# Values' product in three fp32r passes, with the casts and chunks around it in a new order

## The chip, the cores and the metric

One core of a Trainium2 chip (trn2) runs the kernel, in one launch. The metric is the time of the execution on the device in microseconds; lower is better. Engines are called TensorE (PE in the rows; PEld is its weight load), DVE (VectorE), ACT (ScalarE), POOL (GpSimd) and SyncE (SP).

## What is computed

Four graph layers are applied to 128 nodes with 512 features, each as x = x + layer(relu(layernorm(x))). There are 2048 edges. Only the first layer and the start of the second matter here:

```python
def _L0_gnn_ref(x, edge_index, edge_attr, Wk, Wq, Wv, Ek, Eq, Ev, ...):
    s = sigmoid((edge_attr - idx_bias) * idx_mult)
    w = concatenate([s, 1.0 - s], axis=-1)
    rk, rq, rv = w @ Ek, w @ Eq, w @ Ev
    k, q, v = x @ Wk, x @ Wq, x @ Wv
    A = 2.0 * (q @ k.T)
    A = A.at[src, dst].add(sum(q[src] * rk, -1) + sum(k[dst] * rq, -1))
    A = softmax(A / sqrt(512), axis=-1)
    M = A @ v
    return M + segment_sum(A[src, dst][:, None] * rv, src)
```

The second layer is a relational graph convolution, twice: edges have one of 8 types, each type mixes 4 bases of 512x512, and a further 512x512 matrix (loop) and a bias are applied to the node itself. The third is a low-rank layer, the fourth a normalised aggregation with a 512x512 matrix.

## The kernel before

Everything is resident: the 128 nodes are the partitions, and each 512x512 matrix is one tile of 128 x 4 x 512 (four chunks of 128 rows of the matrix), loaded by SyncE in the order head, x, wkq, rows, wv, then w0_0 to w0_4 (loop and bases of the first convolution), and later w1_0 to w1_4, into slots that earlier tiles leave. There is no loop over tiles and no scheduler. Each engine has its list of instructions written out by hand, with semaphores between them, so the order in the code is the order on the engine.

Sums over edges are matmuls with one-hot rows. The edges come in 16 chunks of 128. For each chunk DVE writes pair_oh (128x512, pair_rows(c)), which says the source and the upper part of the target. type_sums(c) on TensorE multiplies it with type_n (type and lower part of the target, scaled with the edge's norm in a high and a low part): four fp32r matmuls of 128x512 a chunk, into ps_t0 and ps_t1. The rows type_n are made by ACT from DVE's type_oh for chunks 1 to 7 (weighted(c), two activations each) and by DVE for chunks 0 and 8 to 15 (weighted_rows(c), two instructions each). They lie in a ring of six, released by t_used. gate_sums(c) does the same with the gates into ps_g.

A product that must be nearly fp32 is done in one of two ways. One is a plain fp32 matmul. The other is three fp32r matmuls: both operands are split into a high part (the value rounded to fp32r, a cast on ACT) and a low part (value minus high part, a subtraction on DVE), and high x high, high x low and low x high are summed in PSUM. The convolutions' matrices are split in halves of a tile: high_half on ACT (high0(k, i) for w0_k, high1 for w1_k; 128x1024 each), low_half on DVE (low0, low1), which writes the low part over the tile itself. The values' product h_t x wv is a plain fp32 one, in ps_b.

Around the first layer the lists read as follows.

- TensorE: gate sums, type_sums(3), the sums over gates (s_done), the values' product (L768, v_done), bias_rows(0) (a matmul of 2 rows, L774), type_sums(4), the transpositions of the probabilities (L779) and of the mass rows (L781), type_sums(5), the message product in four matmuls (L785 to L792, m_done), type_sums(6) to (11), the turn of h1 (L698), the rest of the type sums in two halves, the loop product and the mixes (L811 to L818), the aggregation, the bases (L849 to L863), with the transposition of norm_t (L875) ahead of the last basis.
- ACT: weighted(3), rows_hi (the rows with the low ones masked, L360), high0(0, 0), high0(0, 1), weighted(4), the gates' copy, high0(1, 0), the sums' copy (L368), weighted(5), weighted(6), the exponential (L373), weighted(7), high0(1, 1), v_hi (L378), mass_t and the high part of prob_t, high0(2, 0), high0(2, 1), the statistics and h1 and its high part (L390, L393), three more w0 casts, the high part of h1 turned (L401), high0(4, 1), the copies of ps_t (L404, L406), the adjacency's high parts (L414), g_hl's high parts (L420), the high parts of w1_0 and w1_1, adj_t and norm_t (L426, L427).
- DVE: pair_rows to chunk 15, type_rows to chunk 7, rows_hl (the low part of the rows, in place, L553), then after the sums bias_s and the row maximum (L558 to L563), weighted_rows(8), the masses (L566 to L575), weighted_rows(9), v_lo (L578), the low part of prob_t (L580), weighted_rows(10), low0(0, 0), x1 and its statistics (L586 to L596), weighted_rows(11) to (15), low0(0, 1), and the low parts of h1t, h1, w0 and g_hl.
- SyncE: after the loads of the first wave it waits for kq_done and v_done to load w1_0 and w1_1, and for loop0_used and bases0_used for the rest.

Of the kernel before, what the change touches and what calls it, by code (L numbers as in the profile page):

```python
# [5 lines left out]
ALU = mybir.AluOpType  # L6
ACT = mybir.ActivationFunctionType
F32 = mybir.dt.float32
# [4 lines left out]
P = 128  # L13
# [39 lines left out]
def gnn_stack(nc: bass.Bass, x_d, head_d, biases_d, rows_d, wkq_d, wv_d, conv_d, u_d, vt_d, w3_d, out_d):  # L53
    with ExitStack() as ctx:
        def sb(name, shape, dt=F32):
            return ctx.enter_context(nc.sbuf_tensor(name, shape, dt))
# [7 lines left out]
        def flat(a):  # L64
            return a.rearrange("p c n -> p (c n)")
# [20 lines left out]
        def at(name, shape, dt, offset):  # L86
            return nc.alloc_sbuf_tensor_at(name, shape, dt, offset=base + offset)

        def tile(name, slot, dt=F32):
# [24 lines left out]
        h1_hl = at("h1_hl", [P, 2, D], F32R, KEYS)  # L114
        u_w = sb("u_w", [P, DC, RANK])
# [5 lines left out]
        rows_hi = at("rows_hi", [SPLIT_ROWS, D], F32R, TILE * 11)  # L121
# [76 lines left out]
            kq_done kq_taken kq_turned kq_t_ready qk_done v_done v_hi v_lo  # L198
# [107 lines left out]
        def _(act):  # L306
# [15 lines left out]
            def high0(k, i):  # L322
                high_half(w0[k], w0_hi[k], ld_conv[k], S["w0_hi"], i)

            def high1(k, i):
                high_half(w1[k], w1_hi[k], ld_conv[5 + k], S["w1_hi"], i)
# [34 lines left out]
            high0(0, 0)  # L361
            high0(0, 1)
# [3 lines left out]
            high0(1, 0)  # L366
# [9 lines left out]
            high0(1, 1)  # L376
# [6 lines left out]
            high0(2, 0)  # L383
            high0(2, 1)
# [11 lines left out]
            high0(3, 0)  # L396
            high0(3, 1)
            high0(4, 0)
# [3 lines left out]
            high0(4, 1)  # L402
# [3 lines left out]
            act.copy(t_sb[:, 1, :], ps_t1[:]).then_inc(S["t1_taken"], 1)  # L406

# [10 lines left out]
            for c in range(DC):  # L418
                act.wait_ge(S["agg0_done"], c + 1)
                act.copy(flat(g_hl[:, 0, c, :, :]), agg_banks[c][:]).then_inc(S["g0_hi"], 1)  # L420
            high1(0, 0)
# [47 lines left out]
        def _(dve):  # L469
# [16 lines left out]
            def weighted_rows(c):  # L486
                if c >= NORM_RING:
                    dve.wait_ge(S["t_used"], c - NORM_RING + 1)
                for j in range(2):
                    dve.tensor_scalar(type_n[:, c % NORM_RING, j, :], iota[:, 0:2 * P], keys[:, 2, c:c + 1], norm_hl[:, j, c:c + 1],  # L490
                                      ALU.is_equal, ALU.mult).then_inc(S["type_n_rows_v"], 1)
# [60 lines left out]
            dve.wait_ge(S["rows_masked"], 1)  # L552
            dve.tensor_tensor(rows_hl[:], rows[:], rows_hi[:].bitcast(F32), ALU.subtract).then_inc(S["rows_split"], 1)  # L553
# [21 lines left out]
            dve.tensor_tensor(mass_hl[:, 1, :], gate_mass[:], mass_hl[:, 0, :], ALU.subtract).then_inc(S["mass_rows"], 1)  # L575
            weighted_rows(9)
# [109 lines left out]
        def _(pe):  # L686
# [30 lines left out]
            def type_sums(c):  # L717
                pe.wait_ge(S["pair_rows"], c + 1)
                type_half(c, 0)
                type_half(c, 1).then_inc(S["t_used"], 1)  # L720
# [45 lines left out]
            pe.wait_ge(S["ld_wv"], 16)  # L766
            for c in range(DC):
                last = pe.matmul(ps_b[:], h_t[:, c, :], wv[:, c, :], start=(c == 0), stop=(c == DC - 1))  # L768
            last.then_inc(S["v_done"], 1)

            def bias_rows(k):
                pe.wait_ge(S["rows_split"], 1)
                at_rows = slice(ROW_OF_BIAS[k], ROW_OF_BIAS[k] + 2)
                pe.matmul(conv_acc[k][:], ones_r[at_rows, :], rows_hl[at_rows, :], start=True, stop=False)  # L774

            bias_rows(0)
            type_sums(4)
            pe.wait_ge(S["prob_ready"], 1)
# [3 lines left out]
            type_sums(5)  # L782
# [10 lines left out]
            for c in range(6, GROUPED):  # L793
                type_sums(c)
# [178 lines left out]
```

## Time and profile before

| | us |
|---|---|
| timed runs | 90.7, 91.4, 91.75 (median 91.4) |
| profiled execution, its own time | 90.93 |
| its span, first to last instruction | 89.1 |
| TensorE busy | 84.8 |
| DVE busy | 63.2 |
| ACT busy | 53.3 |

The granted TensorE clock was 1.00 of full speed (2.4 GHz) in the whole span. A row of a timeline has the start in the span and the length of a group of instructions; where instructions of an engine follow each other closely, the next starts up to a tenth before the printed end of the one ahead, so a duration on the path is the distance from start to start. The chain's pieces are without overlap.

### The profile page before, as it was taken

To read this page: it belongs to the slowest core of one execution; us is meant where nothing else is said; L and a number is where in the kernel's file an instruction comes from. 1 tells how busy PE (TensorE), PEld (TensorE's weight loads), DVE (VectorE), ACT (ScalarE), POOL (GpSimd) and SP (SyncE) were. 2 spreads that over 40 slices of the span, in tenths; PEclk is the share of its full clock that TensorE was granted. 3 is DMA by queue.
4 is the path that set the end of the run, shared out by engine and by line. 5 is a ranking of instruction groups with operands and counts; after the bars stand their busy time and mean duration, and the time that the engine had idled before them with its cause. 6 is when DMAs were issued, how large, how long until landed. Compare 5 with 4: busy or idle time off the path is not lost.

```text
span 89.1 us, 1195 instructions
## 1 busy us (share of the span) xinstructions
PE 84.8 (95%) x392; PEld 63.7 (71%) x392; DVE 63.2 (71%) x150; ACT 53.3 (60%) x106; POOL 8.0 (9%) x29
## 2 busy tenths in 40 slices
PE   5999999999999999999999999999999999999970
PEld 3684579774468888898888886688888875676830
DVE  0696999918799895979999999389996017054050
ACT  4589797789989599927798560399700006305200
POOL 6868000000000000000000000510000000000000
PEclk9999999999999999999999999999999999999999
DMA  1799999999999920000770089990000000000003
GB/s 36 264 331 273 382 405 385 390 387 384 342 267 385 356 97 4 0 0 0 203 275 0 28 293 369 368 354 0 0 0 0 7 0 0 0 0 0 0 0 118
DMA packets 8468, 14.94 MB, mean 168 GB/s; under 512 B 1036, under 2 KB 1548, under 8 KB 8463
## 3 DMA queue, kind: packets, MB, share of 16 engines
q1 hardware_dynamic: 8317, 14.74, 47.8%
q10 hardware_dynamic: 146, 0.13, 0.5%
q8 instruction: 3, 0.05, 0.2%
q14 instruction: 2, 0.02, 0.0%
HBM read 14.61 MB, written 0.26 MB: 167 GB/s over the span
## 4 chain that ended last, share of the span: by engine, by line
PE 93%; DVE 2%; issue 1%; ACT 0%; DVEq 0%
PE ps_t L713 17%; PE ps_o L689 5%; PE ps_g L727 4%; PE ps_b L768 4%; PE ps_a L739 4%; PE ps_s L919 2%; PE ps_o L862 2%; PE ps_o L861 2%; PE ps_s L689 2%; PE ps_a L849 2%; PE ps_o L863 2%; PE ps_a L850 2%; PE ps_a L862 2%; PE ps_a L863 2%; PE ps_o L854 2%; PE ps_a L854 2%
## 5 line engine op out<-in xcount | busy, mean ns | idle before, releaser
L496 DVE TENSOR_TENSOR w_lo<-w,w_hi 128x1024 fp32r<-128x1024 f32 x20 | 23.3, 1216 | 0.0
L320 ACT CAST w_hi<-w 128x1024 fp32r<-128x1024 f32 x20 | 19.9, 1061 | 0.6 <-DMA w<-in_conv 0.6
L713 PE MATMUL ps_t<-pair_oh,type_n 128*128 128x512 f32 x64 | 16.9, 407 | 0.0
L713 PEld LDWEIGHTS ps_t<-pair_oh,type_n 128*128 128x128 f32 x64 | 11.7, 188 | 3.0 <-issue 0.5
L478 DVE TENSOR_SCALAR pair_oh<-iota,keys 128x512 fp32r<-128x512 f32 x16 | 6.7, 478 | 0.0
L451 ACT ACTIVATE r<-r,neg_mean 128x256 f32<-128x256 f32 x1 | 0.5, 509 | 10.1 <-DVE neg_mean L654 10.1
L314 ACT ACTIVATE type_n<-type_oh,norm_hl 128x256 fp32r<-128x256 f32 x14 | 6.2, 500 | 0.4 <-DVE type_oh L483 0.4
L490 DVE TENSOR_SCALAR type_n<-iota,keys,norm_hl 128x256 fp32r<-128x256 f32 x18 | 6.2, 405 | 0.0
L303 POOL TENSOR_TENSOR r<-h_hl 128x256 f32<-128x256 f32 x2 | 1.4, 739 | 48.0 <-DVE h_hl L635 48.0
L689 PE MATMUL ps_o<-zeros 128*128 128x256 bf16 x20 | 4.4, 418 | 1.1 <-DVE zeros L507 1.1
L689 PEld LDWEIGHTS ps_o<-zeros 128*128 128x128 bf16 x20 | 2.9, 148 | 2.2 <-DVE zeros L507 1.1
L664 DVE SCALAR_TENSOR_TENSOR r<-ps_a,x 128x512 f32<-128x512 f32 x1 | 0.7, 692 | 5.0 <-PE ps_a L813 5.0
L727 PE MATMUL ps_g<-pair_oh,gate_oh 128*96 128x512 f32 x16 | 4.1, 400 | 0.0
L768 PE MATMUL ps_b<-wv,r 128*128 128x512 f32 x8 | 3.6, 596 | 0.0
L739 PE MATMUL ps_a<-wkq,r 128*128 128x512 f32 x8 | 3.6, 593 | 0.0
L861 PE MATMUL ps_o<-w_hi,g_hl 128*128 128x512 f32 x8 | 3.3, 414 | 0.0
L727 PEld LDWEIGHTS ps_g<-pair_oh,gate_oh 128*96 128x96 f32 x16 | 2.5, 162 | 1.0
L849 PE MATMUL ps_a<-w_hi,g_hl 128*128 128x512 f32 x8 | 3.2, 402 | 0.0
L862 PE MATMUL ps_o<-w_lo,g_hl 128*128 128x512 f32 x8 | 3.2, 394 | 0.0
L850 PE MATMUL ps_a<-w_lo,g_hl 128*128 128x512 f32 x8 | 3.1, 390 | 0.0
L863 PE MATMUL ps_o<-w_hi,g_hl 128*128 128x512 f32 x8 | 3.1, 390 | 0.0
L861 PE MATMUL ps_a<-w_hi,g_hl 128*128 128x512 f32 x8 | 3.1, 389 | 0.0
(287 smaller groups left out, 180.1 us busy)
## 6 DMA issues: line engine op xcount, KB each, us to landing
w<-in_conv SPq DMA_DIRECT2D x10, 1024.0 KB, 11.5
wkq<-in_wkq SPq DMA_DIRECT2D x4, 256.0 KB, 3.9
wv<-in_wv SPq DMA_DIRECT2D x1, 1024.0 KB, 7.7
w<-in_w SPq DMA_DIRECT2D x1, 1024.0 KB, 7.9
bias<-in_biases SPq DMA_DIRECT2D x1, 256.0 KB, 8.5
out<-h SPq DMA_DIRECT2D x2, 128.0 KB, 1.7
rows<-in_rows SPq DMA_DIRECT2D x1, 132.0 KB
r<-in_x ACTq DMA_DIRECT2D x1, 128.0 KB, 2.4
```

Source lines behind the costliest of these rows:

```text
L314: act.activation(type_n[:, c % NORM_RING, j, :], type_oh[:, c % ONES_RING, :], ACT.Copy, scale=norm_hl[:, j, c:c + 1]).then_inc(S["type_n_ ...
L320: act.copy(flat(w_hi[:, c, :]), flat(w[:, c, :])).then_inc(done, 1)
L478: dve.tensor_scalar(pair_oh[:, c, :], iota[:], keys[:, 3, c:c + 1], None, ALU.is_equal).then_inc(S["pair_rows"], 1)
L496: dve.tensor_tensor(flat(w_lo[:, c, :]), flat(w[:, c, :]), flat(w_hi[:, c, :]).bitcast(F32), ALU.subtract).then_inc(done, 1)
L689: pe.matmul(bank[:, 0:HALF], zeros[:, 0:P], zeros[:], start=True, stop=True)
L713: last = pe.matmul(ps_t[i][:], type_n[:, c % NORM_RING, j, i * P:(i + 1) * P], pair_oh[:, c, :], start=(c == 0 and j == 0), stop=(c == EC ...
L727: last = pe.matmul(ps_g[0:GATES * DSTM, :], gate_oh[:, c, :], pair_oh[:, c, :], start=(c == 0), stop=(c == EC - 1))
L739: last = pe.matmul(ps_a[:], h_t[:, c, :], wkq[:, c, :], start=(c == 0), stop=(c == DC - 1))
L768: last = pe.matmul(ps_b[:], h_t[:, c, :], wv[:, c, :], start=(c == 0), stop=(c == DC - 1))
L861: pe.matmul(acc, g_hl[:, 0, c, b, :], w_hi[k][:, c, :], start=False, stop=False)
L862: pe.matmul(acc, g_hl[:, 0, c, b, :], w_lo[k][:, c, :], start=False, stop=False)
L863: last = pe.matmul(acc, g_hl[:, 1, c, b, :], w_hi[k][:, c, :], start=False, stop=(stop and c == DC - 1))
```

## The change

The tiles wv and h_t get high and low parts: wv_hi lies in slot 11, wv_lo over wv itself, ht_hl at the head of slot 10, and rows_hi moves behind it. ACT makes the high parts where the first two w0 casts stood; DVE makes the low parts where rows_hl stood, and rows_hl comes behind the mass rows. The values' product becomes twelve fp32r matmuls. ACT's w0 casts keep their order, but all come later: (0, 0) ahead of the sums' copy, (0, 1) and (1, 0) behind the probabilities, (1, 1) and (2, 0) behind h1, (2, 1) behind h1 turned, (3, 0) behind the copies of ps_t, and (3, 1), (4, 0) and (4, 1) behind g_hl. On TensorE, chunks 4 and 5 of the type sums stand ahead of the transposition of the probabilities, and bias_rows(0) and chunk 6 behind it.

```diff
--- before.py
+++ after.py
@@ -112,13 +112,16 @@
         h1t_hl = at("h1t_hl", [P, 2, DC, P], F32R, GATE_ROWS)
         h2t_hl = at("h2t_hl", [P, 2, DC, P], F32R, ONES)
         h1_hl = at("h1_hl", [P, 2, D], F32R, KEYS)
+        wv_hi = tile("wv_hi", 11, F32R)
+        wv_lo = tile("wv_lo", 1, F32R)
+        ht_hl = at("ht_hl", [P, 2, DC, P], F32R, TILE * 10)
         u_w = sb("u_w", [P, DC, RANK])
         vt_w = sb("vt_w", [RANK, D])
         bias_r = at("bias_r", [1, D], F32, ROWS)
         bias3 = sb("bias3", [P, D])
         rows = at("rows", [SPLIT_ROWS, D], F32, ROWS + 6144)
         rows_hl = at("rows_hl", [SPLIT_ROWS, D], F32R, ROWS + 6144)
-        rows_hi = at("rows_hi", [SPLIT_ROWS, D], F32R, TILE * 11)
+        rows_hi = at("rows_hi", [SPLIT_ROWS, D], F32R, TILE * 10 + 4096)
 
         head = sb("head", [P, INTS + SMALLS])
         ints = head[:, 0:INTS].bitcast(I32).rearrange("p (a e) -> p a e", a=3)
@@ -195,7 +198,7 @@
             iota_ready ident_ready eq_ready mix_w_ready gate_w_ready warm_ready eps_ready
             mean0 ssq0 std0 rstd0 cen0_ready cen0_turned h_t_ready norm_ready gate_z gate_e dstm_rows gate_hi_rows gate_lo_rows
             pair_rows type_rows type_n_rows type_n_rows_v t_half t_used t0_taken t1_taken g_done g_taken s_done s_taken
-            kq_done kq_taken kq_turned kq_t_ready qk_done v_done v_hi v_lo
+            v_parts_hi v_parts_lo kq_done kq_taken kq_turned kq_t_ready qk_done v_done v_hi v_lo
             att_max prob_ready mass_ready mass_hi mass_rows p_turned p_t_hi p_t_lo mass_t_ready rows_masked rows_split low_row_ready m_done x1_ready half1 var1 std1 rstd1 nmr_ready
             h1_ready h1_hi h1_lo h1_turned h1t_hi h1t_lo mix_done adj_hi adj_lo norm_cols_ready  adj_t_ready
             w0_hi w0_lo loop0_used bases0_used agg0_done g0_hi g0_lo conv0_done
@@ -358,12 +361,13 @@
             act.wait_ge(S["ld_split"], 16)
             act.wait_ge(S["low_row_ready"], 1)
             act.activation(rows_hi[:], rows[:], ACT.Copy, scale=low_row[:]).then_inc(S["rows_masked"], 1)
-            high0(0, 0)
-            high0(0, 1)
+            act.copy(flat(ht_hl[:, 0, :, :]), flat(h_t)).then_inc(S["v_parts_hi"], 1)
+            for i in range(2):
+                high_half(wv, wv_hi, S["ld_wv"], S["v_parts_hi"], i)
             weighted(4)
             act.wait_ge(S["g_done"], 1)
             act.copy(gates_sb[0:GATES * DSTM, :], ps_g[0:GATES * DSTM, :]).then_inc(S["g_taken"], 1)
-            high0(1, 0)
+            high0(0, 0)
             act.wait_ge(S["s_done"], 1)
             act.copy(sums[:].rearrange("p w (n m) -> p w n m", m=DSTM),
                      ps_s[:, 0:4 * GATES * DSTM].rearrange("p (n w m) -> p w n m", w=GATES, m=DSTM)).then_inc(S["s_taken"], 1)
@@ -373,15 +377,14 @@
             act.activation(prob[:], att[:, 1, :], ACT.Exp, bias=row_max[:, 1:2], scale=SCALE,
                            accum_out=row_sum[:, 0:1]).then_inc(S["prob_ready"], 1)
             weighted(7)
-            high0(1, 1)
             act.wait_ge(S["v_done"], 1)
             act.activation(v_hi[:], ps_b[:], ACT.Copy, scale=rstd[:, 0:1]).then_inc(S["v_hi"], 1)
             act.wait_ge(S["p_turned"], 1)
             act.copy(mass_t[:], ps_x[0:EV_ROWS, P:2 * P]).then_inc(S["mass_t_ready"], 1)
             act.copy(prob_t[:, 0, :], ps_x[:, 0:P]).then_inc(S["p_t_hi"], 1)
             act.activation(table[:, 2:3], eps[:], ACT.Sqrt).then_inc(S["table_ready"], 1)
-            high0(2, 0)
-            high0(2, 1)
+            high0(0, 1)
+            high0(1, 0)
             act.wait_ge(S["var1"], 1)
             act.activation(std[:, 1:2], moments[:, 1:2], ACT.Sqrt, bias=eps[:]).then_inc(S["std1"], 1)
             act.wait_ge(S["nmr_ready"], 1)
@@ -393,17 +396,17 @@
                 act.activation(h1_hl[:, 0, h], x1[:, h], ACT.Relu, bias=nmr[:], scale=rstd[:, 1:2]).then_inc(S["h1_hi"], 1)
             act.wait_ge(S["deg_ready"], 1)
             act.activation(deg[:, 1:2], deg[:, 0:1], ACT.Sqrt).then_inc(S["deg_std"], 1)
-            high0(3, 0)
-            high0(3, 1)
-            high0(4, 0)
+            high0(1, 1)
+            high0(2, 0)
             for i in range(2):
                 act.wait_ge(S["h1_turned"], i + 1)
                 act.copy(flat(h1t_hl[:, 0, 2 * i:2 * i + 2, :]), turn_banks[0][i][:, 0:HALF]).then_inc(S["h1t_hi"], 1)
-            high0(4, 1)
+            high0(2, 1)
             act.wait_ge(S["t_half"], 1)
             act.copy(t_sb[:, 0, :], ps_t0[:]).then_inc(S["t0_taken"], 1)
             act.wait_ge(S["t_used"], EC)
             act.copy(t_sb[:, 1, :], ps_t1[:]).then_inc(S["t1_taken"], 1)
+            high0(3, 0)
 
             for layer in range(2):
                 for k in range(3):
@@ -418,6 +421,9 @@
             for c in range(DC):
                 act.wait_ge(S["agg0_done"], c + 1)
                 act.copy(flat(g_hl[:, 0, c, :, :]), agg_banks[c][:]).then_inc(S["g0_hi"], 1)
+            high0(3, 1)
+            high0(4, 0)
+            high0(4, 1)
             high1(0, 0)
             high1(0, 1)
             high1(1, 0)
@@ -549,8 +555,14 @@
                 pair_rows(c)
             for c in range(4, ACT_CHUNKS):
                 type_rows(c)
-            dve.wait_ge(S["rows_masked"], 1)
-            dve.tensor_tensor(rows_hl[:], rows[:], rows_hi[:].bitcast(F32), ALU.subtract).then_inc(S["rows_split"], 1)
+            dve.wait_ge(S["v_parts_hi"], 1)
+            dve.tensor_tensor(flat(ht_hl[:, 1, :, :]), flat(h_t), flat(ht_hl[:, 0, :, :]).bitcast(F32),
+                              ALU.subtract).then_inc(S["v_parts_lo"], 1)
+            for i in range(2):
+                c = slice(2 * i, 2 * i + 2)
+                dve.wait_ge(S["v_parts_hi"], 2 + i)
+                dve.tensor_tensor(flat(wv_lo[:, c, :]), flat(wv[:, c, :]), flat(wv_hi[:, c, :]).bitcast(F32),
+                                  ALU.subtract).then_inc(S["v_parts_lo"], 1)
 
             cnt, opened, shut = sums[:, 0, :], sums[:, 1, :], sums[:, 2, :]
             dve.wait_ge(S["s_taken"], 1)
@@ -573,6 +585,8 @@
             dve.tensor_copy(mass_hl[:, 2, :].bitcast(F32R), gate_mass[:]).then_inc(S["mass_rows"], 1)
             dve.wait_ge(S["mass_hi"], 1)
             dve.tensor_tensor(mass_hl[:, 1, :], gate_mass[:], mass_hl[:, 0, :], ALU.subtract).then_inc(S["mass_rows"], 1)
+            dve.wait_ge(S["rows_masked"], 1)
+            dve.tensor_tensor(rows_hl[:], rows[:], rows_hi[:].bitcast(F32), ALU.subtract).then_inc(S["rows_split"], 1)
             weighted_rows(9)
             dve.wait_ge(S["v_hi"], 1)
             dve.scalar_tensor_tensor(v_lo[:], ps_b[:], rstd[:, 0:1], v_hi[:].bitcast(F32), ALU.mult, ALU.subtract).then_inc(S["v_lo"], 1)
@@ -763,9 +777,16 @@
             for k in range(4):
                 last = pe.matmul(ps_s[:, k * n:(k + 1) * n], gates_sb[0:n, k * P:(k + 1) * P], gate_w[:], start=True, stop=True)
             last.then_inc(S["s_done"], 1)
-            pe.wait_ge(S["ld_wv"], 16)
-            for c in range(DC):
-                last = pe.matmul(ps_b[:], h_t[:, c, :], wv[:, c, :], start=(c == 0), stop=(c == DC - 1))
+            pe.wait_ge(S["v_parts_hi"], 1)
+            for c in range(DC):
+                pe.wait_ge(S["v_parts_hi"], 2 + c // 2)
+                pe.matmul(ps_b[:], ht_hl[:, 0, c, :], wv_hi[:, c, :], start=(c == 0), stop=False)
+            pe.wait_ge(S["v_parts_lo"], 1)
+            for c in range(DC):
+                pe.matmul(ps_b[:], ht_hl[:, 1, c, :], wv_hi[:, c, :], start=False, stop=False)
+            for c in range(DC):
+                pe.wait_ge(S["v_parts_lo"], 2 + c // 2)
+                last = pe.matmul(ps_b[:], ht_hl[:, 0, c, :], wv_lo[:, c, :], start=False, stop=(c == DC - 1))
             last.then_inc(S["v_done"], 1)
 
             def bias_rows(k):
@@ -773,13 +794,14 @@
                 at_rows = slice(ROW_OF_BIAS[k], ROW_OF_BIAS[k] + 2)
                 pe.matmul(conv_acc[k][:], ones_r[at_rows, :], rows_hl[at_rows, :], start=True, stop=False)
 
-            bias_rows(0)
             type_sums(4)
+            type_sums(5)
             pe.wait_ge(S["prob_ready"], 1)
             pe.transpose(ps_x[:, 0:P], prob[:], ident[:])
             pe.wait_ge(S["mass_rows"], 2)
             pe.transpose(ps_x[0:EV_ROWS, P:2 * P], mass_hl[:].rearrange("p a b -> p (a b)"), ident[:]).then_inc(S["p_turned"], 1)
-            type_sums(5)
+            bias_rows(0)
+            type_sums(6)
             pe.wait_ge(S["p_t_hi"], 1)
             pe.wait_ge(S["v_hi"], 1)
             pe.matmul(ps_s[:], prob_t[:, 0, :], v_hi[:], start=True, stop=False)
@@ -790,7 +812,7 @@
             pe.matmul(ps_s[:], mass_t[:], rows_hl[0:EV_ROWS, :], start=False, stop=False)
             pe.wait_ge(S["p_t_lo"], 1)
             pe.matmul(ps_s[:], prob_t[:, 1, :], v_hi[:], start=False, stop=True).then_inc(S["m_done"], 1)
-            for c in range(6, GROUPED):
+            for c in range(7, GROUPED):
                 type_sums(c)
             turn(h1, turn_banks[0], "h1_ready", "h1_turned")
             pe.wait_ge(S["pair_rows"], EC)
```

## Rows read from the trace of the kernel before

**Rows 1.** The page: busy time of each engine, and the last chain by engine.

```profile
PE 84.8 (95%) x392; PEld 63.7 (71%) x392; DVE 63.2 (71%) x150; ACT 53.3 (60%) x106; POOL 8.0 (9%) x29
...
PE 93%; DVE 2%; issue 1%; ACT 0%; DVEq 0%
```

**Rows 2.** The chain that ended last, in time: start us, length us, what.

```profile
19.70 3.46 PE ps_b L768 x8
23.16 0.42 PE ps_o L774
23.59 1.13 PE ps_t L713 x4
...
24.93 0.93 PE ps_t L713 x4
...
27.18 5.49 PE ps_t L713 x24
32.67 0.22 PE ps_x L698 x2
...
33.10 3.68 PE ps_t L713 x16
36.78 0.23 PE ps_o L811
...
38.15 0.74 PE ps_a L818 x6
...
52.70 0.11 PE ps_g L875
```

**Rows 3.** Timeline of DVE: start us, length, line, operation, xcount [idle before <-releaser].

```profile
9.88 0.69 DVE L542 TENSOR_TENSOR gate_oh<-gate_oh,gate 128x512 fp32r<-128x512 f32 x1
...
17.54 0.68 DVE L553 TENSOR_TENSOR rows_hl<-rows,rows_hi 66x512 fp32r<-66x512 f32 x1
20.25 0.35 DVE L558 SCALAR_TENSOR_TENSOR bias_s<-ps_a,sums 128x128 f32<-128x128 f32 x1 [2.02 <-ACT sums L368]
...
23.52 0.16 DVE L575 TENSOR_TENSOR mass_hl<-gate_mass,mass_hl 128x2 f32<-128x2 f32 x1
23.60 0.73 DVE L490 TENSOR_SCALAR type_n<-iota,keys,norm_hl 128x256 fp32r<-128x256 f32 x2
24.60 0.75 DVE L578 SCALAR_TENSOR_TENSOR v_lo<-ps_b,rstd,v_hi 128x512 fp32r<-128x512 f32 x1 [0.27 <-ACT v_hi L378]
...
26.26 1.22 DVE L496 TENSOR_TENSOR w_lo<-w,w_hi 128x1024 fp32r<-128x1024 f32 x1
27.40 0.48 DVE L586 SCALAR_TENSOR_TENSOR x<-ps_s,row_sum,r 128x256 f32<-128x256 f32 x1
...
30.12 3.31 DVE L490 TENSOR_SCALAR type_n<-iota,keys,norm_hl 128x256 fp32r<-128x256 f32 x10
```

**Rows 4.** Timeline of ACT.

```profile
13.10 0.72 ACT L360 ACTIVATE rows_hi<-rows,low_row 66x512 fp32r<-66x512 f32 x1
...
16.87 0.91 ACT L314 ACTIVATE type_n<-type_oh,norm_hl 128x256 fp32r<-128x256 f32 x2 [0.41 <-DVE type_oh L483]
...
21.75 0.40 ACT L373 ACTIVATE prob<-att,row_max 128x128 f32<-128x128 f32 x1
...
23.89 0.68 ACT L378 ACTIVATE v_hi<-ps_b,rstd 128x512 fp32r<-128x512 f32 x1
...
30.24 1.10 ACT L390 ACTIVATE h<-x,nmr,rstd 128x256 f32<-128x256 f32 x2 [0.48 <-DVE nmr L596]
...
37.10 0.59 ACT L406 COPY t_sb<-ps_t 128x512 f32<-128x512 f32 x1
...
44.83 3.93 ACT L320 CAST w_hi<-w 128x1024 fp32r<-128x1024 f32 x4
```

**Rows 5.** Instructions that write or read wv: its transfer, and its landing.

```profile
L234 SPq DMA_DIRECT2D wv<-in_wv x1: 399/399/399, 4.0 to 4.0; - x1
...
DMA to landing us min/median/max: 7.7/7.7/7.7
```

## The prediction, made before the change was run

> **What bounds the kernel now.** I read the page first. TensorE is busy for 84.8 us of the 89.1 us span and 93% of the chain that ended last is its own work [rows 1]. So I read the chain in order of time, and after it the timelines of DVE and ACT, to see which margins they have when TensorE comes to need them. The chain shows TensorE at work without a gap from the values' product to the first layer's bases [rows 2]: in this stretch the end moves by exactly what is taken off TensorE's list, as long as nothing that it waits for becomes late. The reader should look in the other groups only for times at which operands become ready. What lies before 19.70 us on TensorE isn't touched.
>
> **The product, the only work that shrinks.** The chain has the values' product as 8 instructions (fp32, two for each of four chunks) from 19.70 to 23.16, 3.46 us, 0.433 each [rows 2]. The change makes 12 fp32r passes of the same shape. The nearest row is the run of six fp32r passes of 128x512 that starts at 36.78 and ends at 38.15: 1.37 / 6 = 0.228 us each [rows 2]. Bounds: 24 passes of the type sums from 27.18 to 32.67 give 5.49 / 24 = 0.229, and the 16 from 33.10 to 36.78 give 0.230 [rows 2]. So 12 x 0.228 = 2.74 us (2.74 to 2.76), a saving of 0.72 us (0.70 to 0.72); v_done comes at 22.44.
>
> By the trace a chunk of fp32 costs 0.865 us, which is 3.8 passes of 0.228 [rows 2]. The Trainium skill, FP8 and Floating Point Precision, section TensorE Precision Notes, says that true fp32 takes four passes through the array. By that rule three of the four passes would cost 3/4 of 3.46 = 2.60 and save 0.86 us in place of 0.72; the fp32r rows of this kernel are slightly longer than the rule wants, and I go by them.
>
> **Does the product get its operands in time?** ACT must now make ht_hl and the two halves of wv_hi, and it does so behind the masked rows. Those start at 13.10 and last 0.72, so ACT is free near 13.7; the wv transfer, issued at 4.0, landed 7.7 us later, at 11.7 [rows 4, 5]. A half tile costs 3.93 / 4 = 0.98 (44.83), and the 128x512 copy about half of that plus a tenth, 0.6: the parts are there at 13.7 + 0.6 + 2.0 = 16.3, before the type rows for which ACT waited until 16.87 in any case [rows 4]. The two w0 casts that stood here go later. From there ACT is level with before: one cast still stands between the gates' copy and the sums' copy.
>
> DVE makes the low parts in the place of rows_hl. It is at this point at 17.54 [rows 3]. The 128x512 subtraction costs 0.60 from start to start (0.69 with its tail; the like row is at 9.88), a 128x1024 one 1.14 (26.26 to 27.40) [rows 3]: 17.54 + 0.60 + 1.14 + 1.14 = 20.42. TensorE asks for the low part of h at 19.70 + 4 x 0.228 = 20.6 (it is there at 18.2) and for that of wv at 21.5 and 22.0 (there at 19.4 and 20.5). So the product doesn't stall; the nearest margin is 1.5 us.
>
> **What the cover costs elsewhere.** Of DVE's 2.88 us of new work, 2.71 us lie in time that it had (the 2.02 us of idle before 20.25, and the 0.68 us of rows_hl that move away) [rows 3]. The rest, 0.17 us, delays bias_s from 20.25 to 20.42, and with it the row maximum, the probabilities on ACT (21.75 to 21.92) and the mass rows (ready at 23.68, now 23.85) [rows 3, 4]. TensorE comes to the transposition of the probabilities at 22.44 + 0.93 + 0.93 = 24.30 (two chunks of type sums of 0.93 each, the cost of the four passes at 24.93 [rows 2]); the margin is 0.45 us, since two chunks stand ahead in place of one and a bias.
>
> Then rows_hl: 23.77 to 24.45 on DVE, and the bias product asks for it at 24.30 + 0.22 = 24.52. This holds by less than a tenth. The order on TensorE from v_done is now: two chunks 1.86, the transpositions 0.22 (24.93 less 23.59 and the 1.13 of the chunk), bias 0.43, a chunk behind the bias 1.13, the message product 1.32 (from 24.93 + 0.93 to 27.18) [rows 2]: 22.44 + 4.96 = 27.40 for m_done, against 27.18. Later by 0.22, but with one more chunk of 0.93 behind it. Net on TensorE -0.71. The bias matmul and the dearer chunk behind it (1.13 against 0.93) are only moved.
>
> Next DVE once more. weighted_rows(9) was at 23.60 with 0.27 us of idle behind it; now it starts at 24.37, v_lo at 25.03 (was 24.60), low0(0,0) at about 26.6 (was 26.26), and x1 at 27.74 (was 27.40) [rows 3]. TensorE asks for v_lo at 26.3 and has it at 25.8. v_hi on ACT isn't late either: the cast that stood ahead of it has gone, and it starts near 23.0 in place of 23.89 [rows 4].
>
> x1 is thus 0.34 us late, and with it h1, h1_hi and the weighted rows of chunks 11 to 15 on DVE (30.12, now 30.46, 0.66 a chunk, ten instructions in 3.31) [rows 3]. TensorE starts on chunk 11 at 27.40 + 4 x 0.915 = 31.06; its first half is ready at 30.87 and its second at 31.2, against a need at 31.29. Chunks 12 to 15 are ready at 31.85, 32.5, 33.2 and 33.8 against needs (second halves) of about 32.6 to 34.0. The turn of h1 comes at 31.97 in place of 32.67 [rows 2]; ACT has h1 at 30.24 + 1.10 + 0.34 = 31.7 [rows 4]. No stall, with margins of one to three tenths. This is the tightest place of all.
>
> **The casts behind.** Six half tiles of w0 move back on ACT. (3,0) stands behind the t_sb copies (the second was at 37.10, so near 36.4 to 37.0 now) and takes until 38.0; the first group of mixes ends at 38.15 + 0.74 - 0.72 = 38.17 [rows 2, 4]. (3,1), (4,0) and (4,1) come behind g_hi and push the high halves of w1: 44.83 - 0.72 + 7 x 0.98 = 51.0, then adj_t and norm_t to 51.6 [rows 4]. TensorE wants norm_t for the transposition at 52.70 - 0.72 = 51.98 [rows 2]. It costs nothing while that margin, 0.4 us, lasts; without it, a microsecond for each on ACT. DVE needs w0_hi(3,1) at 46.9 and gets it at 45.1. SyncE's queue is passed by nothing: only its wait on v_done opens 0.7 us sooner, and that transfer isn't waited for in this stretch.
>
> **The sum.** -0.72 for the product, +0.01 for the rounding of the moved pieces, 0 for waits: -0.7 us. Against the profiled execution (90.93 us, its span 89.1 with 1.8 around it) this gives 90.2. The three timed runs are 90.7, 91.4 and 91.75; the profiled one lies 0.5 below their median of 91.4. For the metric I take 91.4 - 0.7 = **90.7 us**. One per cent, 0.9 us, is about what a measurement of this kernel can tell from no change; the forecast lies just inside it.
>
> **Rivals.**
> (A) The forecast, -0.7, 90.7 us: chance 0.58. Its own range is 90.2 to 91.2.
> (B) A small stall eats most of it. DVE's path to chunk 11 is late by 0.5 us more than I reckon (the rows product at 24.52, or a wait I rounded away). For: its margins there are a tenth or two. Against: DVE's rows of one kind agree to hundredths. Then TensorE waits 0.5 - 0.2 = 0.3 at chunk 11: -0.4, 91.0 us; at a full microsecond of lateness the gain is gone, 91.4 to 91.5. Chance 0.17.
> (C) The bias matmul gets cheaper in its new place. Today it costs 0.43 and makes the next chunk 0.20 dearer, against 0.228 for an ordinary pass [rows 2]. Behind short transpositions the load of its two rows may be hidden: 0.20 to 0.40 more, so -0.9 to -1.1 and 90.3 to 90.5 us. Against: the like matmul with 6 rows, in the message product, is as dear there. Chance 0.17.
> (D) The other side: DVE's low parts don't fit into the idle time but run behind the sums, since ACT's high parts come late. All 2.88 us then lie ahead of bias_s: 23.13, mass rows at 26.56, TensorE waits from 24.30: +2.26 - 0.72 = +1.5, 92.9 us. It decides (over 1% slower) from a lateness of 0.45 + 0.72 + 0.91 = 2.1 us. Against: the parts are there at 16.3, and DVE isn't free before 17.54 [rows 3, 4]. Chance 0.08.
>
> **How the numbers follow.** The range runs from (C)'s 90.3 and the measurement's own spread below it (half of the 1.05 us between the three runs) to the upper end of (B) at 91.5: 89.8 to 91.6. It leaves (D) and a little at the lower end outside, under 2 in 10. Faster by over 1% (under 90.5): three quarters of (C) and about a third of (A), which lies 0.2 us from the line: 0.13 + 0.19 = 0.32. Slower by over 1% (above 92.3): (D), and 0.02 of scatter: 0.10. The rest, 0.58, is within 1%.
>
> **What would show it.** The chain after: 12 pieces of 0.228 for ps_b from 19.70 to 22.4; TensorE busy without a gap to the first bases; m_done at 27.4; the turn of h1 at 32.0; the first loop product at 36.1 in place of 36.78; the norm_t transposition at 52.0; the span 88.4. DVE's bias_s at 20.4 and x1 at 27.7. A wait of TensorE on type_n, rows_hl or mass_hl shows (B) or (D); a bias matmul under 0.3 us shows (C). The forecast is wrong if fp32r passes with both operands just cast are not 0.228 us, or if time given back before 55 us reappears as a wait behind it, of which I see no candidate: from there the transfers and casts are all released by TensorE's own progress.

## The result and the profile after

The changed kernel takes 90.34 us (median of 16 runs, 89.86 to 90.85) against 91.06 us (median of 16, 90.56 to 91.75) for the kernel before: ratio 0.9926, 95% interval 0.9904 to 0.9949. The medians differ by 0.72 us, and the ratio stands for 0.67 us (0.46 to 0.87), where 0.7 was forecast. One of all executions (95.18 us, of e1 below) fell in a slower state and is in no ratio. The absolute time lies 0.36 under the 90.7 of the forecast, since the three runs of before that stood at hand had a median of 91.4, and 16 have 91.06; it is well inside the range of 89.8 to 91.6, and the change is within 1%, the outcome to which the prediction gave 0.58.

The page of the kernel after, first the span, then busy time by engine and the last chain by engine, against [rows 1]:

```profile
span 88.5 us, 1210 instructions
...
PE 84.2 (95%) x396; PEld 64.6 (73%) x396; DVE 65.8 (74%) x153; ACT 55.4 (63%) x109; POOL 8.0 (9%) x29
...
PE 93%; DVE 2%; issue 1%; ACT 0%; DVEq 0%
```

TensorE has 0.6 us less work and the same share of the chain; DVE has 2.6 us more and ACT 2.1 us more. The granted TensorE clock was 1.00 up to 87 us of the 88.5; only behind that, where TensorE has no instruction left, was it lower. The chain that ended last, in time (start, length, what), against [rows 2]:

```profile
18.94 0.90 PE ps_s L778 x8
19.84 0.96 PE ps_b L783 x4
20.79 0.92 PE ps_b L786 x4
21.71 0.91 PE ps_b L789 x4
22.62 1.82 PE ps_t L727 x8
...
24.65 0.42 PE ps_o L795
25.07 1.12 PE ps_t L727 x4
...
27.51 4.58 PE ps_t L727 x20
32.09 0.22 PE ps_x L712 x2
...
36.21 0.23 PE ps_o L833
```

The product is now three groups of four passes, 19.84 to 22.62: 2.78 us in place of 3.46. Behind them stand two chunks (1.82), the transpositions, the bias product, one chunk of 1.12, the message product, and m_done at 27.51. The first loop product starts at 36.21.

One offset must be taken off before stamps of two executions are compared: all that TensorE does here begins 0.14 us later than before (the sums over gates at 18.94, before at 18.80). This head differs from execution to execution: over all the traces ACT's first use of x came between 3.41 and 4.23 us, and the first pair of turns on TensorE took from 0.22 us (before) over 0.33 us (after) to 0.68 us (e1). Over the profiled executions the sums over gates start between 18.30 and 19.44. So I compare a stretch: from the first matmul of the sums over gates to the first of the loop product, by the starts in TensorE's timeline (they lie 0.16 to 0.17 us ahead of the chain's pieces where TensorE doesn't wait). It is 36.62 - 18.64 = 17.98 us before and 36.04 - 18.78 = 17.26 us after, 0.72 less. From there to DVE's last instruction it is 50.37 and 50.36: nothing of it is given back.

DVE and ACT of the kernel after, where the new work lies and where the margins were said to be thin, against [rows 3, 4]:

```profile
17.68 0.69 DVE L559 TENSOR_TENSOR ht_hl<-r,ht_hl 128x512 fp32r<-128x512 f32 x1
18.29 2.35 DVE L564 TENSOR_TENSOR wv_lo<-wv,wv_hi 128x1024 fp32r<-128x1024 f32 x2
20.56 0.35 DVE L570 SCALAR_TENSOR_TENSOR bias_s<-ps_a,sums 128x128 f32<-128x128 f32 x1
...
23.41 0.16 DVE L587 TENSOR_TENSOR mass_hl<-gate_mass,mass_hl 128x2 f32<-128x2 f32 x1
...
26.23 1.21 DVE L502 TENSOR_TENSOR w_lo<-w,w_hi 128x1024 fp32r<-128x1024 f32 x1
27.55 0.48 DVE L600 SCALAR_TENSOR_TENSOR x<-ps_s,row_sum,r 128x256 f32<-128x256 f32 x1
```

```profile
13.86 0.61 ACT L364 CAST ht_hl<-r 128x512 fp32r<-128x512 f32 x1
14.37 2.00 ACT L323 CAST wv_hi<-wv 128x1024 fp32r<-128x1024 f32 x2
17.01 0.91 ACT L317 ACTIVATE type_n<-type_oh,norm_hl 128x256 fp32r<-128x256 f32 x2 [0.64 <-DVE type_oh L489]
...
51.06 0.40 ACT L433 ACTIVATE norm_t<-ps_g,deg 128x128 f32<-128x128 f32 x1
```

DVE goes through almost without idle up to x1, ahead of which it waits a tenth: the three subtractions start at 17.68 and 18.29, and bias_s follows them at 20.56. ACT still waits for type rows behind the new casts (0.64 us ahead of 17.01).

### The profile page after: what moved, and what is told of

Read it like the earlier page. It is cut to its first block, busy times and chain, and to the rows that moved or that the text cites. A ratio compares the mean times of both kernels' runs of the same rounds, so it can differ in the third digit from the quotient of the medians.

```text
span 88.5 us, 1210 instructions
## 1 busy us (share of the span) xinstructions
PE 84.2 (95%) x396; PEld 64.6 (73%) x396; DVE 65.8 (74%) x153; ACT 55.4 (63%) x109; POOL 8.0 (9%) x29
## 4 chain that ended last, share of the span: by engine, by line
PE 93%; DVE 2%; issue 1%; ACT 0%; DVEq 0%
PE ps_t L727 17%; PE ps_o L703 5%; PE ps_g L741 4%; PE ps_a L753 4%; PE ps_s L941 2%; PE ps_o L884 2%; PE ps_o L883 2%; PE ps_s L703 2%; PE ps_a L871 2%; PE ps_o L885 2%; PE ps_a L872 2%; PE ps_a L884 2%; PE ps_o L876 2%; PE ps_a L883 2%; PE ps_o L871 2%; PE ps_a L876 2%
## 5 line engine op out<-in xcount | busy, mean ns | idle before, releaser
L883 PE MATMUL ps_o<-w_hi,g_hl 128*128 128x512 f32 x8 | 3.3, 414 | 0.0
L871 PE MATMUL ps_a<-w_hi,g_hl 128*128 128x512 f32 x8 | 3.2, 402 | 0.0
L872 PE MATMUL ps_a<-w_lo,g_hl 128*128 128x512 f32 x8 | 3.1, 390 | 0.0
L885 PE MATMUL ps_o<-w_hi,g_hl 128*128 128x512 f32 x8 | 3.1, 390 | 0.0
L871 PE MATMUL ps_o<-w_hi,g_hl 128*128 128x512 f32 x8 | 3.1, 389 | 0.0
L884 PE MATMUL ps_a<-w_lo,g_hl 128*128 128x512 f32 x8 | 3.1, 389 | 0.0
```

The lines of the kernel that those rows point to most:

```text
L871: pe.matmul(acc, g_hl[:, 0, c, b, :], w_hi[k + b][:, c, :], start=False, stop=False)
L883: pe.matmul(acc, g_hl[:, 0, c, b, :], w_hi[k][:, c, :], start=False, stop=False)
L884: pe.matmul(acc, g_hl[:, 0, c, b, :], w_lo[k][:, c, :], start=False, stop=False)
```

## Experiments

Each kernel is the changed one with the edit shown. Ratios are to the kernel before, run beside it; e1, e10 and e11 have six runs each, the others twelve; the stretch is the one just defined, from the profiled execution.

| kernel | ratio, 95% interval | stretch, us |
|---|---|---|
| before | 1 | 17.98 |
| changed | 0.9926 (0.9904 to 0.9949) | 17.26 |
| e1_old_pe_order | 1.0163 (1.0115 to 1.0211) | 18.86 |
| e2_old_order_rows_early | 0.9947 (0.9918 to 0.9976) | 17.52 |
| e3_casts_back | 1.0054 (1.0024 to 1.0084) | 18.4 |
| e4_fp32_product | 1.0006 (0.9970 to 1.0042) | 18.01 |
| e5_dve_late_06 | 0.9979 (0.9945 to 1.0013) | 17.57 |
| e6_dve_late_12 | 1.0015 (0.9982 to 1.0048) | 17.98 |
| e7_padded | 0.9912 (0.9881 to 0.9944) | 17.14 |
| e8_w3_split | 0.9899 (0.9860 to 0.9939) | 17.25 |
| e10_padded_low_late | 0.9851 (0.9803 to 0.9898) | 16.52 |
| e11_all_three | 0.9843 (0.9798 to 0.9889) | 16.49 |
| e12_low_late_alone | 0.9939 (0.9911 to 0.9967) | 17.26 |

In e3 the sums over gates themselves start late; there the stretch is taken from chunk 3 (starts 17.39 and 36.69, 19.30, against 17.87 to 36.04, 18.17, in the changed kernel), and 1.13 is added to 17.26.

### Is it the product? The plain product put back

```diff
-            act.copy(flat(ht_hl[:, 0, :, :]), flat(h_t)).then_inc(S["v_parts_hi"], 1)
-            for i in range(2):
-                high_half(wv, wv_hi, S["ld_wv"], S["v_parts_hi"], i)
...
+            for c in range(DC):
+                last = pe.matmul(ps_b[:], h_t[:, c, :], wv[:, c, :], start=(c == 0), stop=(c == DC - 1))
```

> The changed kernel with the plain fp32 product of before; the casts and subtractions for its parts are left out, all moves stay. Theory T: the product takes 3.46 us in place of 2.78 and nothing else on TensorE's list changes: 91.0 us, ratio 1.000 (0.998 to 1.002). Rival O (the new order on TensorE and ACT carries part of the gain): 90.4 to 90.8 us, ratio 0.993 to 0.997.

Ratio 1.0006, stretch 18.01. The chain has the product back at 3.46, and the pieces behind it take what they take in the changed kernel, to within 0.04 us (the two chunks 1.86 in place of 1.82):

```profile
20.31 3.46 PE ps_b L771 x8
23.78 1.86 PE ps_t L716 x8
```

The gain is the product's: without it the stretch is 0.03 from the kernel before. What was moved on TensorE and ACT brings nothing by itself (the runs alone would leave room for 0.3 us, the trace doesn't).

### What the moved chunks are for

e1 gives TensorE its old order and nothing else:

```diff
+            bias_rows(0)
             type_sums(4)
-            type_sums(5)
             pe.wait_ge(S["prob_ready"], 1)
...
-            bias_rows(0)
-            type_sums(6)
+            type_sums(5)
             pe.wait_ge(S["p_t_hi"], 1)
```

> The changed kernel with TensorE's order of before: the bias product and chunk 4 ahead of the transposition of the probabilities, chunk 5 behind it; everything else as changed. Theory T (TensorE's list sets the end, and a wait counts only from the moment TensorE asks): the bias product is asked for at 22.6 us, right behind the values' product, and the low rows are there only at 24.2, since DVE makes them behind the mass rows. TensorE waits 1.5 us; all of it is on the path: 91.06 - 0.7 + 1.5 = 91.9 us, ratio to before 1.009. Rival R (the move of the two chunks only matters for the probabilities, and the list has slack behind them): no wait that counts, 90.3 to 90.6 us.

Ratio 1.0163; the stretch is 1.60 longer than in the changed kernel. The chain leaves TensorE and goes through DVE to the low rows, for which the bias product waits:

```profile
24.01 0.61 DVE rows_hl L589
...
24.66 0.49 PE ps_o L795
25.15 1.13 PE ps_t L727 x4
```

The 1.6 us are Theory T's 1.5 and a tenth. The ratio is beyond the 1.009 that I forecast: it says some 2.1 us more than the changed kernel takes, 1.7 at the lower end of its interval. The two profiled executions differ by 92.47 - 90.33 = 2.14 us, of which 1.60 lie in the stretch and 0.49 in the head, which this edit doesn't touch. I count 1.6 as shown; why the runs have more is open.

e2 has the same order, and DVE makes the low rows ahead of the low parts of h and wv, as before:

```diff
+            dve.wait_ge(S["rows_masked"], 1)
+            dve.tensor_tensor(rows_hl[:], rows[:], rows_hi[:].bitcast(F32), ALU.subtract).then_inc(S["rows_split"], 1)
             dve.wait_ge(S["v_parts_hi"], 1)
```

> As e1, and DVE makes the low rows ahead of the low parts of h and wv again, as before. Theory T: the bias product has its operand at once; DVE is 0.6 us later at bias_s (21.2 in place of 20.6), so the mass rows are ready at 24.2, just when TensorE asks (22.62 + 0.42 + 1.13 = 24.17). m_done comes near 26.7, x1 is as before bound by DVE at 27.5. Wait at most 0.1: 90.4 us, ratio 0.993, the same as the changed kernel: then the two chunks ahead are not needed for the gain. Rival R2 (the chunks ahead of the probabilities are what hides DVE's new work, 0.6 of it comes out): 91.0 us, ratio 0.999.

Ratio 0.9947, stretch 0.26 longer than in the changed kernel. Small pieces lengthen on TensorE:

```profile
22.59 1.13 PE ps_t L727 x4
...
23.84 0.19 PE ps_x L802
24.03 0.98 PE ps_t L727 x4
...
25.25 0.31 PE ps_s L808
```

The transposition of the mass rows takes 0.19 in place of 0.11, the chunk behind it 0.98 in place of 0.93, the second message matmul 0.31 in place of 0.23. These are operands that are just late: before both, the weight load of TensorE (PEld) waited for DVE.

```profile
23.75 0.08 PEld L802 LDWEIGHTS ps_x<-ident,mass_hl 128*6 128x6 f32 x1 [0.29 <-DVE mass_hl L589]
...
25.06 0.19 PEld L808 LDWEIGHTS ps_s<-v_lo,prob_t 128*128 128x128 f32 x1 [0.25 <-DVE v_lo L592]
```

So the two chunks ahead of the probabilities are worth 0.26 us, not the 0.6 of the rival and not quite the 0.1 that I gave them; the intervals of e2 and of the changed kernel overlap, and the traces tell them apart. What matters is that the bias product moves when its operand moves.

### ACT's casts back in their places

```diff
                 high_half(wv, wv_hi, S["ld_wv"], S["v_parts_hi"], i)
+            high0(0, 0)
+            high0(0, 1)
             weighted(4)
...
-            high0(1, 1)
-            high0(2, 0)
+            high0(3, 0)
+            high0(3, 1)
+            high0(4, 0)
             for i in range(2):
                 act.wait_ge(S["h1_turned"], i + 1)
```

> The changed kernel with the ten w0 casts of ACT in their old places, the first two behind the new casts of wv. Theory T: ACT ends (0, 1) at 18.2 in place of 16.3, weighted(4) at 19.0, and copies the gates' sums at 19.0 in place of 18.07; TensorE waits for that copy behind chunk 3, 0.6 to 0.7 us, and nothing later is late: 91.0 us, ratio 0.999. Rival (casts are hidden wherever they stand): 90.3 us, ratio 0.992. Rival (the delay adds up in the probabilities too): 91.5 or more.

Ratio 1.0054, 1.13 us worse than the changed kernel in the stretch; I had forecast 0.999 and a wait of 0.6 to 0.7. TensorE's timeline has both waits:

```profile
17.39 1.07 PE L727 MATMUL ps_t<-pair_oh,type_n 128*128 128x512 f32 x4
19.12 1.13 PE L778 MATMUL ps_s<-gate_w,r 96*128 96x96 f32 x8 [0.66 <-ACT r L371]
...
36.69 0.47 PE L833 MATMUL ps_o<-w_hi,h1t_hl 128*128 128x512 f32 x1
```

The weight loads of the sums over gates, in TensorE's load queue (PEld):

```profile
19.12 0.97 PEld L778 LDWEIGHTS ps_s<-gate_w,r 96*128 96x128 f32 x8 [1.08 <-ACT r L371]
```

The gates' copy comes late by the 0.66 us forecast, but the eight small matmuls behind it then take 1.13 in the chain in place of 0.90. The copy is the operand that is loaded as weights, so the load starts only with it, at 19.12; in the changed kernel it starts at 18.70, while chunk 3 is still at work (until 18.94). The second place I had missed: the three casts ahead of h1_hi turned end at 35.73, in the changed kernel the two end at 34.36, so the first loop product waits too and takes 0.47 for 0.23. That makes 1.20 us in all: 0.66 of waiting and 0.23 of restart at the gates, 0.07 and 0.24 at the loop product. Moving the casts is thus a part without which the change would have lost: the new casts of wv fit only into the time that the old ones leave.

### How much cover DVE had

One (e5) and two (e6) useless subtractions of 128x512 ahead of bias_s; shown is e6, e5 has the first alone:

```diff
+            dve.tensor_tensor(h1[:], iota[:], iota[:], ALU.subtract)
+            dve.tensor_tensor(t_sb[:, 0, :], iota[:], iota[:], ALU.subtract)
             cnt, opened, shut = sums[:, 0, :], sums[:, 1, :], sums[:, 2, :]
```

> The changed kernel with one useless 128x512 subtraction (0.6 us) more on DVE, right ahead of bias_s. Theory T by the margins of the trace of the changed kernel: the mass rows are ready at 24.2 and asked for at 24.55, the low rows at 24.8 and asked for at 24.66 (+0.1), x1 at 28.0 in place of 27.55, the second half of chunk 11 at 31.45 against a need at 31.5. In all 0.1 to 0.2 us: 90.45 to 90.55. Rival (DVE is as good as on the path): +0.6, 90.95. Rival (margin beyond reach): 0.

> As e5 with two such subtractions (1.2 us). Theory T: mass rows ready at 24.77 against 24.55, low rows at 25.4 against 24.9: 0.5 to 0.7 us of waiting on TensorE; x1 near 28.6, its second half of chunk 11 asked for at 32.0 and ready at 32.05. In all +0.6 to +0.8: 91.0 to 91.1 us, so the second 0.6 us costs nearly its full length and the first almost nothing. Rival (on the path throughout): +1.2, 91.5. Rival (waits are absorbed): 0.

Stretches 17.57 and 17.98: the first 0.6 us cost 0.31, the second 0.41. The 0.72 of both is what I forecast for e6 (0.6 to 0.8), the 0.31 is more than the 0.1 to 0.2 for e5; the knee is softer than computed. In e5 it is the bias product that waits for the low rows, as said, but it starts again with a load that nothing covers (0.49 for 0.42), and five chunks later there is another tenth:

```profile
24.34 0.61 DVE rows_hl L590
...
24.98 0.49 PE ps_o L796
...
27.92 4.69 PE ps_t L728 x20
```

(4.69 for five chunks, against 4.58 in the changed kernel.) In e6 the head was 0.46 earlier, but DVE's chain to the low rows ends at 24.91, in e5 at 24.95, so TensorE waits that much longer.

### The bias product and the mass rows with 128 rows

Here the surcharge of the small matmuls was tested, rival (C)'s subject. The rows tile is padded with zeros to 128 rows, the stationary operand has ones in the two wanted rows, and the mass rows are turned with zeros beside them:

```diff
-                at_rows = slice(ROW_OF_BIAS[k], ROW_OF_BIAS[k] + 2)
-                pe.matmul(conv_acc[k][:], ones_r[at_rows, :], rows_hl[at_rows, :], start=True, stop=False)
+                pe.matmul(conv_acc[k][:], bias_w[:, k, :], rows_hl[:], start=True, stop=False)
...
-            pe.matmul(ps_s[:], mass_t[:], rows_hl[0:EV_ROWS, :], start=False, stop=False)
+            pe.matmul(ps_s[:], mass_t[:], rows_hl[:], start=False, stop=False)
```

> The changed kernel with the three small matmuls (bias products of 2 rows, mass product of 6 rows) padded with zero rows to 128: the stationary operand has ones only in its two rows, the mass rows are transposed with zeros beside them. By the trace such a matmul takes 0.42 and makes the next 0.2 dearer, since its weight load starts only when the matmul ahead is done. Theory K (it is the few rows that keep the load from running ahead): 0.39 less at the first bias, 0.39 less in the message product, up to 0.2 less at the second bias: 90.34 - 0.9 = 89.4 us, ratio to before 0.982, less a wait of 0.1 at chunk 11. Rival (the surcharge belongs to the place in the list, not to the rows): 90.3 us, ratio 0.992.

Ratio 0.9912, far from the 0.982 of the forecast and only 0.12 us less in the stretch than the changed kernel, and yet Theory K holds for the two matmuls of this stretch: they cost 0.24, and the next chunk 0.92 (shown with e10 below). The weight loads say why. In the changed kernel the load of the bias product waits 0.22 us and starts with its matmul, and the load behind it waits until that matmul is nearly done (24.58 to 25.07):

```profile
24.58 0.18 PEld L795 LDWEIGHTS ps_o<-rows_hl,ones_r 2*128 2x128 f32 x1 [0.22 <-issue]
25.00 0.76 PEld L727 LDWEIGHTS ps_t<-pair_oh,type_n 128*128 128x128 f32 x4 [0.24 <-issue]
```

With 128 rows (here e10) neither load waits, and the second starts at 24.02, long before the bias product is done (24.42):

```profile
23.91 0.19 PEld L800 LDWEIGHTS ps_o<-rows_hl,bias_w 128*128 128x128 f32 x1
24.02 0.89 PEld L732 LDWEIGHTS ps_t<-pair_oh,type_n 128*128 128x128 f32 x4
```

The bias rows stand at row 32 of the tile and the mass rows at row 0, and both have the surcharge, so it isn't their position. The second bias product, near 55 us, brought nothing (50.41 us from the loop product to the end, 50.36 in the changed kernel): behind it TensorE waits for ACT's h_hl in any case.

In e7 TensorE stops later:

```profile
26.18 1.14 DVE w_lo L506
27.31 0.41 DVE x L605
...
30.03 0.33 DVE type_n L500
...
30.50 1.20 PE ps_t L732 x4
```

DVE's low0(0, 0) ran until 27.31 and x1 started then, though the message product was done at 26.46. So the weighted rows of chunk 11 came late: TensorE waited 0.37 us for them, and then the chunk took 1.20 in place of 0.92, since here too the late operand is the one that is loaded as weights. My forecast had left this path out, except for a tenth. e10 takes low0(0, 0) out of that path:

```diff
             weighted_rows(10)
-            low0(0, 0)
...
             for c in range(11, EC):
                 weighted_rows(c)
-            low0(0, 1)
+            low0(0, 0)
```

> e7 (the padded small matmuls, whose trace had m_done 0.8 us sooner and then 0.65 us of waiting and restarting at chunk 11) with one more edit: on DVE the subtraction low0(0, 0), 1.14 us, moves from ahead of x1 to behind the weighted rows, and low0(0, 1) behind the low part of h1. Theory X (the gain of e7 was eaten because DVE's own path, not m_done, sets x1): x1 starts at m_done, 0.8 us sooner than in e7, the wait at chunk 11 goes, and the whole 0.8 comes out: ratio to before 0.984, 89.6 us. Rival (chunk 11 waits for something else, the ring or the statistics' chain): ratio 0.991 as e7.

Ratio 0.9851, stretch 16.52: 0.62 less than e7. Theory X holds. The chain is on TensorE throughout:

```profile
24.18 0.24 PE ps_o L800
24.42 0.92 PE ps_t L732 x4
...
25.80 0.24 PE ps_s L817
...
26.27 4.59 PE ps_t L732 x20
```

The same move of low0 in the changed kernel:

> The changed kernel with the later low0(0, 0) and low0(0, 1) alone. In the changed kernel's trace DVE ends low0(0, 0) at 27.37 and TensorE ends the message product at 27.51, so both paths to x1 meet within 0.15 us. Theory X: x1 is set by m_done there, the move brings nothing: ratio 0.992 to 0.993. Rival (DVE's path already holds the changed kernel back, and part of its gain lies there): ratio 0.989 or less.

Ratio 0.9939, stretch 17.26, the same to the hundredth as the changed kernel. DVE now sits idle for 1.39 us ahead of x1, and x1 comes no sooner: there m_done sets it, and the two paths to x1 were level.

### The same edit at the last product

```diff
-            for i in range(2):
-                h = slice(i * HALF, (i + 1) * HALF)
-                for c in range(DC):
-                    last = pe.matmul(w3_banks[i][:, 0:HALF], cen_t[:, c, :], w3[:, c, h], start=(c == 0), stop=(c == DC - 1))
-                last.then_inc(S["w3_done"], 1)
+            for c in range(DC):
+                pe.matmul(ps_s[:], cen_hi[:, c, :], w3_hi[:, c, :], start=(c == 0), stop=False)
+            for c in range(DC):
+                pe.matmul(ps_s[:], cen_hi[:, c, :], w3_lo[:, c, :], start=False, stop=False)
+            for c in range(DC):
+                last = pe.matmul(ps_s[:], cen_lo[:, c, :], w3_hi[:, c, :], start=False, stop=(c == DC - 1))
```

> The changed kernel with the same edit at the last product (cen x w3): three fp32r passes of 128x512 in one bank, w3's casts on ACT and subtractions on DVE where both are idle before the end of the second convolution, and both halves of y taken by DVE. Theory T: 12 x 0.228 = 2.74 in place of 3.7 us, less 0.42 for the second half of y that now stands behind the first: -0.5 us, 89.8 us, ratio 0.987. Rival (the low part of the turned activations comes late, or the cast tail is not covered): 90.3 us or more.

Ratio 0.9899. From the loop product to the end it is 50.08 in place of 50.36, a gain of 0.28, not 0.5. TensorE's first matmul of the product to DVE's first read of it took 84.71 - 80.91 = 3.80 us in the changed kernel (to the second half of y) and 84.29 - 81.17 = 3.12 in e8: 0.68 saved, not the 0.96 of the forecast. In the changed kernel ACT read the first half of y at 82.97, while TensorE was still at the second; in e8 both halves are ready only at the end, and the second stands behind the first on DVE, which costs 0.44:

```profile
81.17 1.17 PE L950 MATMUL ps_s<-w_hi,cen_hi 128*128 128x512 f32 x4 [0.17 <-DVE cen_hi L681]
...
82.18 1.09 PE L952 MATMUL ps_s<-w_lo,cen_hi 128*128 128x512 f32 x4
...
84.29 0.48 DVE L703 TENSOR_SCALAR r<-ps_s,rstd 128x256 f32<-128x256 f32 x1 [2.20 <-PE ps_s L955]
84.69 0.48 DVE L704 TENSOR_SCALAR r<-ps_s,rstd 128x256 f32<-128x256 f32 x1
```

All of it together:

> e10 and e8 together: the padded matmuls, the later low0 and the last product in three fp32r passes. The stages don't overlap, so their gains should add: 0.984 less the 0.003 that e8 gave against the changed kernel: ratio 0.981, 89.3 us. Rival (the cast tail of the last product gets exposed when the earlier part is shorter): 0.984 or more.

Ratio 0.9843, 89.53 us beside 90.95 for the kernel before: the lowest median of all, though short of the 0.981 of the forecast. Its stretch is 16.49, and the rest 50.18, against 16.52 and 50.38 in e10: 0.23 us less in all. It isn't the cast tail of the rival: w3's low halves are made by 69.9 us, the product starts at 80.8. The intervals of e10 and e11 overlap, so that the last product adds to it is shown only by its own trace and by e8's. Whether two halves in turn, each in three passes, would keep the 0.44 was not run.

## Why the prediction was right, point by point

**The product.** 12 passes were put at 0.228; they took 2.78 / 12 = 0.232, the first four 0.96 and the others 0.92 and 0.91. The saving was 0.68 in the chain, against 0.72. The stretch has 0.72, since the two chunks behind the product took 1.82 where I had put 1.86: two errors of 0.04 that cancel. The measured saving sides with the rows. The Trainium skill, FP8 and Floating Point Precision, section TensorE Precision Notes, has four passes for true fp32, and by that rule three of them would have saved an estimated 0.86. Four passes of 0.228 would be 0.912 a chunk, and the fp32 chunk took 0.865.

**Operands.** ACT's parts were ready at 16.37 (said: 16.3, plus the offset); DVE's subtractions took 20.56 - 17.68 = 2.88 as said. bias_s came 0.31 later than before, 0.17 after the offset of 0.14, as said.

**DVE to x1.** Here the estimate was too late: the last mass row was ready at 23.57 in place of 23.85 plus the offset. The kernel before had, in its profiled execution, 0.45 us of idle between the reciprocal and the first cast of the mass rows, which the kernel after doesn't have (23.20 follows 23.01). The trace of e4, the other kernel with the fp32 product, has an idle time like it one instruction on. First the row of before, then that of e4:

```profile
23.31 0.17 DVE L572 CAST mass_hl<-gate_mass 128x2 fp32r<-128x2 f32 x1 [0.45 <-DVE row_sum L570]
...
23.97 0.17 DVE L574 CAST mass_hl<-gate_mass 128x2 fp32r<-128x2 f32 x1 [0.29 <-issue]
```

From the reciprocal to what follows the mass rows DVE took 0.89 and 0.80 us in these two traces, and 0.47 or 0.48 in all eleven with three passes. I had carried that idle along as if it were work; what it was is open. It was in my favour, and that is luck: the margin of under a tenth at the bias product was never put to the test. The low rows were there at 24.16 and asked for at 24.65. So x1 started at 27.55, set by m_done at 27.51, and no longer by DVE, as I had computed (27.74); that m_done lies within 0.03 of the 27.54 forecast (27.40 plus the offset) owes nothing to DVE's path.

**Margins behind.** Chunk 11 had its rows, the turn of h1 came at 32.09 (said: 31.97, plus 0.14), the loop product at 36.21 (said: 36.1). norm_t started at 51.06, was ready at 51.46, and its transposition stands at 52.12 in the chain; by this reckoning the margin was 0.66, not 0.4, but its load as weights starts at 51.73 already, 0.27 behind it. The seven casts cost nothing: TensorE doesn't wait for norm_t, and behind the casts of the second convolution ACT idles for 10 us. The span is 88.5 (said: 88.4, plus the offset).

**Rivals.** (B)'s stall didn't come, but its places were named rightly: with 0.6 us more on DVE it opens at the bias product and a little at chunk 11 (e5), and in e7 chunk 11 is where TensorE stopped. (C) is refuted for the place, and its cause shown: behind short transpositions the bias product still costs 0.42 (24.65 above) and the next chunk 1.12; it is the few rows (e7, e10). (D) has its shape in e6, where 1.2 us of lateness took the whole gain; I had put the point at which one loses by 1% at 2.1 us.

**The metric.** The difference was sized right, the level not: a median of three runs was taken as the level, and the profiled execution (90.93) was nearer to the 91.06 of sixteen.

## What to carry to other kernels

When one engine fills the chain, a shorter form of its work comes out one to one, as long as the preparation lies in idle time of the others and every operand is there before it is asked for; the preparation's place must be bought by moving other work back (e3), and a consumer must move with its operand (e1). After such a gain look which second path has become level with the first: the next 0.75 us on TensorE (e7) brought 0.12 until one subtraction of 1.14 us left DVE's path (e10). Where the gain has the same form elsewhere, count what the new form takes away too, such as a first half that was read while the second was still being made (e8).

## What the runs showed of the hardware

- A matmul with 2 or 6 rows of contraction took 0.42 us and the one behind it 0.2 more, in place of 0.23: its weight load and the one behind it started only when the matmul ahead was all but done (24.58 and 25.00 in the changed kernel). With zeros up to 128 rows it took 0.24 and the next chunk 0.92. The sums over gates, with 96 rows, were loaded ahead (18.70 for 18.94); where between 6 and 96 rows it changes, no run shows.
- A wait of TensorE costs more than its idle time. The group behind it was 0.23 longer in e3 (1.13 for 0.90) and 0.28 longer in e7 (1.20 for 0.92). In both, the late operand was the one that is loaded as weights. Where it was the other one, the low rows of the bias product, the piece was 0.07 longer (0.49 for 0.42 in e1 and e5).
- A 128x512 product in fp32 took 0.865 us a chunk (two instructions of 0.433) and 0.695 in three fp32r passes (0.232 each), a fifth less; the parts cost ACT 2.5 us and DVE 2.9 us.
